# Normalised input in two buffers, u and gate projections alternating, r ahead of v, first transposes on TensorE, tail weights converted in every pass

### What does this kernel compute?

```python
xn   = layernorm(x)
u    = xn @ Wi.T ;  gate = xn @ Wg.T                 # 1024 -> 1536
y    = causal_conv4(u) + conv_b                      # per channel
ig   = sigmoid(y @ lru_Wi.T + bi) ; rg = sigmoid(y @ lru_Wg.T + bg)
alpha = exp(-8 * softplus(lam) * rg)
h[t] = alpha[t] * h[t-1] + sqrt(1 - alpha[t]**2 + 1e-6) * ig[t] * y[t]
attn = (gelu(gate) * h) @ Wo.T                       # 1536 -> 1024
xr, xk = mu * xn + (1 - mu) * previous_token(xn)     # mu_r, mu_k
ffn  = sigmoid(xr @ W_r.T) * (square(relu(xk @ W_k.T)) @ W_v.T)
out  = x + attn + ffn
```

### What does the change do?

There are two buffers of xn, used by turns, and xk and xr share one buffer xs. The stages of a pass become: u and gate groups by turns, k, the recurrence's gates, the tail. xk is made during u and gate, xr during the recurrence's gates, and the next pass's tokens are loaded once, then get statistics, normalisation and DMA transposes during k, the recurrence's gates and the tail. In the tail, the r groups run two tiles ahead of v. In the first pass all eight token blocks are asked for at once (five of them in the slots of the residual), and TensorE transposes them by products with an identity, evicted by ScalarE and VectorE; the first three weights wait for the fifth, seventh and eighth block. The weights of the tail (wr, wv, wo) are no longer stored as bfloat16: every pass loads them as float32 and converts them on the way. The tanh of r shares its slots with the input gate's (seven). Cut to its core:

```diff
-N_U, N_XT, N_XTN, N_XA, N_TMP, N_AL, N_TI, N_TG, N_TR = 3, 3, 2, 10, 3, 6, 6, 2, 3
+AHEAD = 2
+N_U, N_XT, N_XTN, N_XA, N_TMP, N_AL, N_TT, N_TG = 3, 3, 2, 10, 3, 6, 7, 2
...
-    steps = []
+    steps = [[("r", j, h) for j in range(AHEAD) for h in range(2)]]
     for s in range(ND + LAG):
         step = []
-        if s < ND:
-            step += [("r", s, 0), ("v", s, 0), ("r", s, 1), ("v", s, 1)]
+        for h in range(2):
+            if s < ND:
+                step.append(("v", s, h))
+            if s + AHEAD < ND:
+                step.append(("r", s + AHEAD, h))
...
-    o = [("wi", j, G_U + 2 * j + 1) for j in range(NH)]
+    o = []
+    for j in range(NH):
+        o += [("wi", j, g_u(j, 1)), ("wg", j, g_g(j, 1))]
     o += [("wk", j, G_K + 2 * j + 1) for j in range(ND)]
-    o += [("wg", j, G_G + 2 * j + 1) for j in range(NH)]
     for j in range(NH):
         o += [("lwi", j, G_L + 4 * j + 2), ("lwg", j, G_L + 4 * j + 3)]
-    for s in range(ND + LAG):
-        if s < ND:
-            o += [("wr", s, G_T["r", s, 1]), ("wv", s, G_T["v", s, 1])]
-        if s >= LAG:
-            o += [("wo", s - LAG, G_T["o", s - LAG, 1])]
+    for step in TAIL:
+        for kind, j, h in step:
+            if h == 0:
+                o.append(("w" + kind, j, G_T[kind, j, 1]))
...
-    xn = sb("xn", [128, ND * XP], BF16)
-    xk = sb("xk", [128, ND * T], BF16)
-    xr = sb("xr", [128, ND * T], BF16)
+    xn = [sb(f"xn{i}", [128, ND * XP], BF16) for i in range(2)]
+    xs = sb("xs", [128, ND * T], BF16)
...
+    def on_vector(b, k):
+        return k == 1 and b % 2 == 1
...
+    def evict_first(e, b, k):
+
+        e.wait_ge(p_t, 2 * b + k + 1)
+        src = psum[2 * (b % 4) + k][:, :].rearrange("p (j n) -> p j n", j=4)
+        dst = xn_tiles(0, 4 * k, 4 * k + 4, 16 + b * BT, BT)
+        if on_vector(b, k):
+            e.tensor_copy(dst, src).then_inc(v_ev, 1)
+        else:
+            e.activation(dst, src, AF.Copy).then_inc(a_ev, 1)
...
+        e.wait_ge(g_id, 2)
+        for b in range(NB):
+            e.wait_ge(a_xtn, b + 1)
+            for j in range(ND):
+                if b >= 4 and j % 4 == 0:
+                    first_evicted(e, b - 4, j // 4)
+                q = j % 4
+                mm = e.matmul(psum[2 * (b % 4) + j // 4][:, q * 128:(q + 1) * 128],
+                              normal(b)[:, j * 128:(j + 1) * 128], ident[:, :],
+                              start=True, stop=True)
+                if q == 3:
+                    mm.then_inc(p_t, 1)
         for c in range(NCH):
             for j in range(NH):
                 for h in range(2):
                     if j == 0:
-                        xn_landed(e, c, range(4 * h, 4 * h + 4))
-                    group(c, G_U + 2 * j + h, "wi", j, h,
-                          lambda k: xnv(k, h), None)
+                        if c == 0 and h == 0:
+
+                            first_evicted(e, 5, 0)
+                            first_evicted(e, 5, 1)
+                        xn_landed(e, c, h)
+                    group(c, g_u(j, h), "wi", j, h, lambda k: xnv(c, k, h), None)
+                    group(c, g_g(j, h), "wg", j, h, lambda k: xnv(c, k, h), None)
...
+                conv(c, j, 0)
+                conv(c, j, 1)
+                if j < ND:
+                    shift_k(c, 2 * j)
+                    shift_k(c, 2 * j + 1)
...
+                for b in range(3):
+                    stats(c + 1, b)
+                scales(c + 1, 0, 3)
+                stats(c + 1, 3)
+                scales(c + 1, 3, 4)
+            for i in range(4):
+                shift_r(c, i)
+            for lo, hi in BATCHES:
+
+                for q in range(lo, hi):
+                    recur(c, q)
+                    if hi < 20 and q >= lo + 2:
+                        i = hi + 2 * (q - lo - 2)
+                        if i < 16:
+                            shift_r(c, i)
+                            shift_r(c, i + 1)
+                    if last:
+                        continue
+                    if 9 <= q < 12:
+                        stats(c + 1, q - 5)
+                    elif q == 15:
+                        scales(c + 1, 4, 7)
+                    elif q == 21:
+                        stats(c + 1, 7)
...
+                restore(c, j)
+                evict_u(c, j, 0)
+                gelu(c, j, 0)
+                evict_u(c, j, 1)
+                save(c, j)
+                gelu(c, j, 1)
+                if j < ND:
+                    shift_k(c, 2 * j)
+                    shift_k(c, 2 * j + 1)
...
+                if j == 2:
+                    deviation(c + 1, 0, 3)
+                elif 3 <= j < 6:
+                    normalize(c + 1, j - 3)
+                elif j == 6:
+                    deviation(c + 1, 3, 4)
+                elif j == 7:
+                    normalize(c + 1, 3)
+            done = 0
             for lo, hi in BATCHES:
                 for q in range(lo, hi):
                     gates(c, q)
+                    if done < 16:
+                        shift_r(c, done)
+                        done += 1
                 for q in range(lo, hi):
                     root(c, q)
-                if hi == 24 and not last:
-                    e.wait_ge(v_mv, NB * (c + 2))
-                    e.activation(sd[:], mv[:, 1::2], AF.Sqrt, bias=cb[:, 1:2]
-                                 ).then_inc(a_sd, 1)
+                if last:
+                    continue
+                if hi == 16:
+                    deviation(c + 1, 4, 7)
+                elif hi == 20:
+                    normalize(c + 1, 4)
+                elif hi == 24:
+                    deviation(c + 1, 7, 8)
...
+                if c == 0 and m < 3:
+
+                    e.wait_ge(d_f[(4, 6, 7)[m]], 16)
                 if i >= RING:
-                    before = WORDER[(m - RING) % NW][2]
-                    e.wait_ge(p, NG * ((i - RING) // NW) + before + 1)
-                s = wslot(c, m)
-                if c == 0:
-                    if m >= RING:
-                        e.wait_ge(d_s[s], landed(m - RING, RING))
-                    e.dma_start(wview(c, nm, j),
-                                w_in[nm].ap()[j * 128:(j + 1) * 128, :]
-                                ).then_inc(d_w[s], 16)
-                    continue
-                if i - RING < NW:
-                    e.wait_ge(d_s[s], landed(i - RING, RING))
-                if c == 1:
-                    e.wait_ge(d_s[m % RING], landed(m, RING))
-                e.dma_start(wview(c, nm, j),
-                            w_scr[nm].ap()[j * 128:(j + 1) * 128, :]
+                    cb_, mb = divmod(i - RING, NW)
+                    e.wait_ge(p, NG * cb_ + WORDER[mb][2] + 1)
+                    if cb_ == 0 and mb < NKEPT:
+                        e.wait_ge(d_s[s], landed(mb, RING))
+                if c == 0 or m >= NKEPT:
+                    src = w_in[nm]
+                else:
+                    src = w_scr[nm]
+                    if c == 1:
+                        e.wait_ge(d_s[m % RING], landed(m, RING))
+                e.dma_start(wview(c, nm, j), src.ap()[j * 128:(j + 1) * 128, :]
                             ).then_inc(d_w[s], 16)
...
         e.dma_start(cv[:], cvec_d.ap()[:, :]).then_inc(d_cv, 16)
-        for b in range(N_XT):
-            load_block(use_first(b), 0, b)
         for b in range(NB):
-            transpose_block(0, b)
-            if b + N_XT < NB:
-                load_block(use_first(b + N_XT), 0, b + N_XT)
+            e.dma_start(tokens(0, b), xt_d.ap()[b * BT:(b + 1) * BT, :]
+                        ).then_inc(d_f[b], 16)
...
-                store_weights(0, WPOS["lwi", 0])
+                store_weights(0, NH)
             if not last:
-                for b in range(NB):
-                    if b >= N_XT:
-                        e.wait_ge(v_mv, NB * (c + 1) + b - N_XT + 1)
-                    else:
-                        e.wait_ge(a_xtn, NB * (c + 1))
-                    load_block(use_stat(c, b), c + 1, b)
+                for b in range(N_XT):
+                    load_tokens(c + 1, b)
             if c == 0:
-                store_weights(WPOS["lwi", 0], WPOS["wr", 0])
+                store_weights(NH, 2 * NH + ND)
+            if not last:
+                for b in range(NB // 2):
+                    transpose_block(c + 1, b)
+                    load_tokens(c + 1, b + N_XT)
+                    if c == 0:
+                        store_weights(2 * NH + ND + 2 * b, 2 * NH + ND + 2 * b + 2)
+            if c == 0:
+                store_weights(2 * NH + ND + NB, NKEPT)
+                e.wait_ge(a_xtn, NB)
             for i in range(N_XA):
                 load_residual(c, i)
-            if not last:
-                e.wait_ge(v_mv, NB * (c + 2))
-                for b in range(N_XT):
-                    load_block(use_norm(c, b), c + 1, b)
-                e.wait_ge(p, NG * c + G_L)
-                e.wait_ge(v_halo, c + 1)
```

(222 more changed lines are left out.)

183 lines of the change are left out of this document (72 added, 111 removed).

### What does the profiler show before the change?

How to read it: one execution, slowest core, us unless ns; L and a number is a source line. 1 busy time by engine, 2 the same in 40 slices (tenths; PEclk the granted TensorE clock), 3 DMA queues, 4 the chain that set the end, 5 groups by cost and what they waited for, 6 DMA issues and landing times.

```text
span 1435.0 us, 21352 instructions; the slowest of 8 cores (1414.5 to 1435.0 us)
## 1 busy us (share of the span) xinstructions
PE 1347.0 (94%) x6144; PEld 602.3 (42%) x6144; DVE 802.5 (56%) x1166; ACT 816.0 (57%) x1296; POOL 171.9 (12%) x324
## 2 busy tenths in 40 slices
PE   0789999998899999999899999999999999999999
PEld 0334444443334444444344444444444444444444
DVE  3793356663459344676357743666556931467632
ACT  3758467762235846776325774778433584677500
POOL 1111111000111111101011111101111111010110
PEclk9999999999999999999999999999999999999999
DMA  8767997869972273215954237222855223221252
GB/s 185 173 121 142 217 226 172 204 143 220 199 238 79 76 234 123 89 48 113 210 155 139 74 87 276 82 71 63 211 181 192 75 75 105 66 84 53 71 165 95
DMA packets 102784, 198.58 MB, mean 138 GB/s; under 512 B 43280, under 2 KB 43280, under 8 KB 102672
## 3 DMA queue, kind: packets, MB, share of 16 engines
q0 software_dynamic: 30720, 100.68, 30.4%
q1 hardware_dynamic: 71952, 96.55, 22.7%
HBM read 172.02 MB, written 41.94 MB: 149 GB/s over the span
## 4 chain that ended last, share of the span: by engine, by line
PE 55%; DVE 17%; issue 10%; DMA 7%; ACT 7%; SPq 2%; DVEq 1%; ACTq 0%; POOLq 0%
PE pb L263 55%; DVE tmp L350 9%; DVE tmp L376 3%; DMA xn<-xtn 2%; DVE tmp L363 2%; DMA out<-xa 2%; DVE tmp L366 2%; DMA xt_sb<-xt 2%; ACT tg L537 1%; ACT ti L532 1%; SPq L691 1%; ACT tmp L562 1%; ACT L532 1%; DMA ring<-wo 1%; DMA wr_s<-ring 1%
## 5 line engine op out<-in xcount | busy, mean ns | idle before, releaser
L263 PE MATMUL pb<-y,ring 128*128 128x512 bf16 x2304 | 497.9, 379 | 0.0
L263 PE MATMUL pb<-xn,ring 128*128 128x512 bf16 x1536 | 337.1, 381 | 46.0 <-DMA xn<-xtn 42.8
L263 PEld LDWEIGHTS pb<-y,ring 128*128 128x128 bf16 x2304 | 225.4, 98 | 271.9
L263 PEld LDWEIGHTS pb<-xn,ring 128*128 128x128 bf16 x1536 | 150.3, 98 | 231.2 <-issue 53.7
L263 PE MATMUL pb<-gg,ring 128*128 128x512 bf16 x768 | 170.9, 382 | 5.1 <-DMA ring<-wo 5.1
L363 DVE SCALAR_TENSOR_TENSOR tmp<-ti,tmp 128x512 f32<-128x512 f16 x96 | 65.9, 687 | 184.6 <-ACT tmp L562 184.6
L350 DVE SCALAR_TENSOR_TENSOR tmp<-u,cv,tmp 128x512 f32<-128x512 bf16 x192 | 143.7, 748 | 18.5 <-ACT tmp L508 7.5
L263 PE MATMUL pb<-ka,ring 128*128 128x512 bf16 x512 | 126.8, 392 | 20.5 <-DVE tmp L394 11.6
L263 PE MATMUL pb<-xr,ring 128*128 128x512 bf16 x512 | 125.9, 390 | 6.6 <-ACT tr L635 5.7
L263 PE MATMUL pb<-xk,ring 128*128 128x512 bf16 x512 | 113.2, 379 | 6.3 <-ACT tmp L508 6.3
L263 PEld LDWEIGHTS pb<-gg,ring 128*128 128x128 bf16 x768 | 75.4, 98 | 97.5 <-issue 8.2
(11 more groups left out here) (64 smaller groups left out, 1216.3 us busy)
## 6 DMA issues: line engine op xcount, KB each, us to landing
xt_sb<-xt SPq DMA_DIRECT2D x56, 512.0 KB, 7.6
xa<-x SPq DMA_DIRECT2D x64, 256.0 KB, 6.4
out<-xa SPq DMA_DIRECT2D x64, 256.0 KB, 3.8
ring<-lwi_s POOLq DMA_DIRECT2D x36, 384.0 KB, 3.4
ring<-lwg_s POOLq DMA_DIRECT2D x36, 384.0 KB, 3.3
ring<-wi_s POOLq DMA_DIRECT2D x36, 256.0 KB, 3.5
ring<-wg_s POOLq DMA_DIRECT2D x36, 256.0 KB, 2.9
ring<-wo_s POOLq DMA_DIRECT2D x24, 384.0 KB, 4.1
```

What stands on the lines that cost most here:

```text
L263: mm = e.matmul(psum[n % 8][:, :], w[:, k * 128:(k + 1) * 128], moving(k), start=(k == 0), stop=(k == nk - 1))
```

### How long did it take before?

| what | value |
|---|---|
| time, median of 3 runs (lowest to highest) | 1424.54 us (1423.52 to 1427.46) |
| profiled execution: its time, its span | 1436.57 us, 1435.0 us |
| spans of the 8 cores in it | 1414.5 to 1435.0 us |
| TensorE matmul busy | 1347.0 us (94%), 6144 products |
| VectorE busy, ScalarE busy | 802.5 us (56%), 816.0 us (57%) |
| convolution step on VectorE (line 350) | 748 ns each, x192 |
| DMA | 198.58 MB, mean 138 GB/s |
| HBM read, written | 172.02 MB, 41.94 MB |

### Faster or slower?

Change in run time: -1.5%.

The kernel with the change takes 1404.64 us (1403.64 to 1407.5, 4 runs) against 1426.0 us (1423.52 to 1430.36) before on the same chip: a ratio of 0.985, 95% interval 0.982 to 0.988. It is faster by 21.4 us, where about 50 us were forecast.

What follows compares the result with a forecast made beforehand. TensorE was taken to bound the kernel almost throughout. Gains of 22 + 8 + 10 + 12 = 52 us, against losses of 0 to 10, led from 1424.5 us to 1376; predicted 1375 us, 1350 to 1400.

Steps and rivals of the forecast that it cites:

- the term set against the gains: Float32 weights in all four tails, and ScalarE and VectorE busier in the recurrence's gates: 0 to 10 us lost.
- The start: Before steady products: all eight token blocks asked for at once, steady work near 24 us instead of 46.3, about 22 us less.
- the estimate of 5 us for what follows: At the start, after blocks load in 18 us: last block's statistics, normalisation, transposes and evictions add about 5 us.
- The u stage: A gate group between u groups gives VectorE time for convolution; most of 9.6 us behind u's evictions goes, 8 us summed.
- The tails: Tail stages: 10 us from r ahead of v, plus 12 us from stores and half the transposes gone.
- r ahead of v: Tails: takes most of 5.7 us behind r's tanh and some of 11.6 us behind VectorE; 10 us summed.
- less memory traffic: First tail: weight stores and half the transposes gone, 12 us back, including the waits on wv.
- The way to the other side: Converting loads can't keep up; four tails each lose 17.7 us, some 53 us more, about 1430 us; slower 0.03.
- The base of the sum: Whole kernel: 1435 us span, 6144 products needing 1321 us, about 114 us of start, end, waits and lost clock.

### Why was the prediction wrong?

The forecast was 1375 us (1350 to 1400); the kernel took 1404.6. The direction was right, and TensorE gained time in every stage where a gain was forecast. The step that failed is the term set against the gains: 0 to 10 us for float32 weights and for ScalarE and VectorE being busier in the recurrence's gates, a size for which the prediction gave no working. ScalarE's part alone cost about 40 us.

**The main cause: ScalarE's cycle in the recurrence's gates had no room.** ScalarE works through a pass's 24 gate tiles in seven batches, five of four tiles and two of two. For a batch of four TensorE needs 20.7 us, and ScalarE needed 20.9 before. The change puts four more operations, ScalarE's half of the shift that makes xr, into each of the first four batches (each lasts 0.70 us and adds 0.6 us, since operations overlap by 0.1 us in the timeline), and the batch becomes 23.0 us. Once ScalarE has fallen behind by the eight PSUM banks, TensorE waits for it. With a fourth slot for the recurrence's temporary, so that ScalarE no longer waits 4.1 us for VectorE in a batch, and with everything else of the change in place, the kernel took 1364.3 us, about 40 us less (the kernel before took 1431.1 us beside it, and 1426.0 beside the change alone). By stages the fourth slot took 23.3 us off the gates and 22.7 us off the tails, 46 us of a profiled span of 1406 us; as medians of the eight cores 17.5 and 21.8 us. The kernel before, given nothing but one more ScalarE operation in 16 of the 24 tiles, went from 1431.1 to 1457.6 us.

The added operations are not the whole of it: cut to 32 of 512 columns they gave back 16 us (1388.6), nearly all of the gates' loss and little of the tails'. The rest went with the waits for a slot, which the kernel before had too. And on the profiled core, the slowest, ScalarE also entered the first pass's gates 20 us behind TensorE, after a wait of 10.95 us for a DMA transpose; that pass's gates took 136.8 us, on the other cores 129.5 to 134.5.

**How it could have been read before.** ScalarE's busy time in the gates was in the prediction's rows, 79.8 us of 100, and looks like room. The page before had the rest, 82.1 us of idle time ahead of ScalarE's squares, ended by VectorE's scan:

```profile
L560 ACT ACTIVATE tmp<-al 128x512 f32<-128x512 f32 x96 | 59.5, 620 | 82.1 <-DVE tmp L376 82.1
```

In a batch these are waits of 1.81 and 2.27 us, and they lie inside ScalarE's own chain: the third and fourth square need a slot of tmp that VectorE frees only after its scan. Busy time plus such waits filled the batch. The Trainium skill (Perfetto Trace Analysis, Identifying the Most-Contended Engine) takes the occupancy of Vector, Scalar and GPSIMD as a fair measure of how close they are to roofline. In this trace that distance was no room for more work: ScalarE at 80% was already at the pace that its buffers set. The next section of the same page of the Trainium skill, Optimization Strategy, says that the same gap repeating on the engine that should be saturated can mean too few buffers; the trace agrees, with 2.08 us on TensorE in batch after batch, gone with one more slot.

**VectorE's added work was not it.** With VectorE's half of the shift cut to 32 columns of 512 the kernel took 1402.7 us and the batch stayed at 23.0 us; with ScalarE's half cut so it took 1388.6 us and the batch 21.4. VectorE matters through the slots that it frees, not through the work that the change gave it.

**The start: mis-sized.** Predicted 22 us less, steady work near 24 us; it began at 29.3, 17.0 us less. The token blocks came as expected: the weight load that waits for the eighth block was issued at 18.6 us. But the estimate of 5 us for what follows was 10.7, because each block passes ScalarE for its square root, its normalisation (1.24 us) and one or two evictions (0.6 us each), and TensorE's eight groups of transposing products follow one another at that pace, from 11.7 to 28.5 us.

**The u stage: right, and more than said.** Predicted 8 us, 12.1 measured over u, gate and k. With a gate group between the u groups VectorE has time for its three convolution steps, and the 9.6 us for which TensorE waited for the eviction of u are gone.

**The tails: the sum agrees by luck.** Predicted 10 us from r ahead of v plus 12 us from less memory traffic, 22; the profiles' slowest cores show 23.3, the medians of the eight cores 10.4. Without ScalarE's delay the tails would have given 46.0 us between the slowest cores (436.8 to 390.8), or 32.2 between the medians. The delay took back the rest: the first v groups wait for banks that ScalarE empties late, because it is still behind with the recurrence. The waits for VectorE in the tails (11.6 us in the four passes) are gone and waits for ScalarE have come (about 15 us on the profiled core). How much of this r ahead of v did by itself no run shows.

**The way to the other side did not happen.** Converting float32 weights in all four tails was to starve TensorE for some 53 us. After the change TensorE waits for no weight load at all, where it had waited 14.8 us on the profiled core before. What made them go is open, since fewer stored copies and another order of the loads came together.

**The base of the sum.** The terms were read from the slowest core of the profile before (1435.0 us), which waited 14.8 us for weights and 5.7 us for r's tanh in the tails; core 7 of the same execution, at 1414.5 us, waited 8.3 us for weights and not at all for that tanh. Between the slowest cores of the two profiles the change brings 29.0 us, between the medians of the eight cores 21.0, in the timed runs 21.4; terms that only one core shows belong in the sum with less.

The sum as it was, between the slowest cores: start 17.0, u stage 12.1, tails 46.0 less 22.7, gates 23.3 lost, together 29 us; the prediction had 22 + 8 + 22 less 0 to 10.

### What carries over to other kernels?

Before moving work to an engine that looks 80% busy, lay out one period of its work in the timeline and add its waits to its busy time: if both together last as long as the bottleneck's period, there is no room, and each operation that is added comes out of the kernel's time. Ask then which of the waits a buffer would take away; here one slot of 2 KB a partition was worth 40 us and the added operations cost nothing. A bottleneck with several banks ahead hides such a deficit for a few batches and pays it later, in a stage that looks unrelated: here half of the loss fell in the tails. And read the terms of a sum from the median of the cores, not from the slowest alone.

### What did the runs show of the hardware that was not expected?

TensorE's waits cost more than their own length. After some of them the next 96 products took 22.57 us where they otherwise took 20.88. The mean granted clock over the stretch from 225 to 250 us, which begins with products, has a wait of 2.09 us in it and then such slow products, is 0.93 of 2.4 GHz (the third figure from the end of the row below); the other level is 1.2 GHz. With the fourth slot, and no waits after the start, the mean clock was 1.00 on the dies' median cores.

```profile
225.00:250.00 25.00, 22.91 (x100) 9.85 (x98) 21.35 (x33) 18.75 (x27) 2.11 (x4) 0.93 0.59 122
```

A change of ScalarE's function table, 1.28 us, comes twice in each batch, 2.6 us of the 23.0. The Trainium skill (ScalarE: Activation LUTs, What ACT_TABLE_LOAD costs) gives about 1283 ns for the load, as the trace does, and 2.66 us for a whole switch with a drain; here the load starts 0.02 us after the operation ahead of it has ended, and the next operation 0.02 us after the load, so that these traces show no drain.
